# A gather table of two-pixel entries, turned from a centred frame, in a chip-wide deformable-convolution kernel

## The chip, the cores and the metric

The kernel runs as one program on the 8 NeuronCores of one Trainium2 chip. Each core computes the same thing for its own quarter of one of the two images (one image for cores 0 to 3, the other for cores 4 to 7), so all eight run the same instructions on different data. The metric is the device time in microseconds of the slowest core. TensorE is written PE below, VectorE DVE, ScalarE ACT, GpSimd POOL and SyncE SP.

## The reference, cut to what matters

The input is `x`, 2 images of 32 channels by 64 by 64. Layer 0 is an attention over four sampled points per pixel, a projection, a batch norm and a gelu; its result is added to `x`. Then the sum is normalised per image and channel (a group norm with one channel a group), and layer 1, a modulated deformable 3 by 3 convolution, runs on the normalised image:

```python
v = x + layer0(...)                       # residual
n = (v - mean) / sqrt(var + eps)          # per image and channel
offset = conv3x3(n, w_p); m = sigmoid(conv3x3(n, w_m))
p = offset + p_0 + p_n                    # 9 sampled points a pixel
x_off = sum over 4 corners of g_corner * gather(padded n, corner)
x_off = x_off * m
out = v + conv(x_off, w_conv, stride=3)   # one 32x32 matrix a tap
```

Each of the nine taps of a pixel is a bilinear sample of the padded image at a place that the data decides: two neighbouring columns in each of two neighbouring rows. The scale 1/sqrt(var + eps) and the mean are one number each per channel.

## The kernel before, in words

Layer 0 takes the first 112 us. Its windows are weighed by DVE and summed by PE; the change does not touch it. The second part, `layer1()` on each engine, is a chain of short stages:

- DVE adds layer 0's result to `x` (`add_layer0`) and takes statistics; PE shares them over the partitions (`combine(4, ...)`), DVE reads mean and variance (`aggregate`), POOL raises the variance to the power -1/2 (`invert`), and `finish_affine` (L1206) makes scale and shift.
- PE selects the core's own rows with their neighbours (`select_region`, three pieces, L783), DVE subtracts the mean and masks the border (`copy_region`, L1603). This region is only centred; its scale goes into the weights of the offset convolution (`scale_conv1`, L1611). `start_conv1` (L831) makes offsets and modulations, ACT copies them out (`copy_conv`), `end_conv1` (L846) turns them so that a partition is a pixel.
- DVE normalises the whole image of the core into a padded frame `xq` (`normalise`, L1219, and `normalise_edge`, L1227, for the row shared with the partition group above). A partition of `xq` holds one channel of one of four strips of image rows.
- Taps 0 to 2 are gathered. For this the frame is turned by PE transposes into rows (`make_rows`, L755): chunk `c` of nine is four transposes, one for each corner of the bilinear sample, into one of four PSUM banks (`table_bank`), and a copy by ACT (even chunks) or DVE (odd chunks) to `trow` (`copy_row`, L577 and L1595). SP sends `trow` to a DRAM table in four transfers (`SENT`, `send_rows`, L452) and three small ones for the last rows (`last_rows`, L415). An entry of the table is 128 numbers: the four corners of one place, 32 channels each. POOL waits for all seven transfers, then issues 24 indirect DMAs (`gather`, L511): for each of eight tiles of 128 pixels three gathers, one for each tap, of one entry a pixel. A tile's gathers wait for the arrival of the tile before.
- Taps 3 to 8 are interpolated densely. PE turns the frame into columns (`make_columns`, L771, copied by DVE's `copy_columns`), spreads the horizontal places (`spread_columns`, L1007, made into weights by ACT's `column_weights`, L687), and multiplies (`interpolate`, L1018); DVE weighs the rows and adds (`weigh_rows`, L1335). `row_weights` (L1313) and `corner_weights` (L1293) are the vertical and the corner weights of a group of four tiles.
- For each tile, DVE weighs the gathered corners (`weigh_corners`, L1469), then the rows of the next tile; PE turns the samples (`turn_samples`, L1039), ACT copies them, and `convolve_samples` (L1060) applies the tap matrices. SP stores the result.

Every engine has one queue, and the order in each is written out by hand. The order around the change on PE is, at the end of `layer1` for PE: `select_region(1)`, `select_region(2)`, `start_conv1(0)`, the wait for the normalised frame, `make_columns(0)`, `spread_columns(0, 0)`, the wait for the edge, `make_columns(1)`, `end_conv1(0)`, `make_rows([0, 1, 2, 3])`, `spread_columns(0, 1)`, `make_rows([4, 5])`, `make_columns(2)`, `spread_columns(0, 2)`, `make_rows([6, 7, 8])`, `make_columns(3)`, and then `interpolate`. A second group's places (`second_places`) are worked out by DVE in four pieces between the first tiles.

Of the kernel before, what the change touches and what calls it, by code (L numbers as in the profile page):

```python
# [4 lines left out]
ALU = mybir.AluOpType  # L5
# [8 lines left out]
P = 128  # L14
# [24 lines left out]
CHUNKS = list(range(PT))  # L39
SENT = [range(0, 2), range(2, 4), range(4, 6), range(6, PT)]  # L40
# [59 lines left out]
LATER = dict(conv_w1=4 * 32, above=P, grid0=12, conv_fold=27, rows=NG * TT, rows1=NG1 * TT, sel=SLOTS * C, grid1=27, grid2=27, w4=9 * C, steps1=WROWS, frame=REGION * WP, spread=SPREADS * P, wd0=C, wd=C, wd2=C,  # L100
# [12 lines left out]
def build(nc, x, conv_x, win_x, table_own, table_other, early, middle, later, columns, out):  # L113
    with ExitStack() as ctx:
# [10 lines left out]
        table1 = nc.dram_tensor("table1", [TAB, P], F32, kind="Internal").ap()  # L125
# [27 lines left out]
        wdsb = [later_of["wd0"], later_of["wd"], later_of["wd2"]]  # L153
# [15 lines left out]
        edge = sb("edge", [P, 2])  # L169
# [3 lines left out]
        trow = xc_all[:, 0:Q * PT * P].rearrange("p (q t w) -> p q t w", q=Q, t=PT)  # L173
# [113 lines left out]
        norm_xq = sem("norm_xq")  # L287
        edge_mm = sem("edge_mm")
# [37 lines left out]
        conv1_scaled = sem("conv1_scaled")  # L326
        spread_mm = sem("spread_mm")
# [78 lines left out]

        def column_rows(k):

            return xcol.rearrange("p (s r c) -> p r s c", s=SLOTS, c=C)[:, TT * k:TT * (k + 1), :, :]
# [5 lines left out]
        def last_rows(tab):  # L415

            at = ((Q - 1) * QFLAT + FULL * PT) * P
            return [(bass.AP(tab.tensor, FULL * PT * P, [[PT * P, 1], [QFLAT * P, Q], [1, REST * P]]),
                     trow[FULL:FULL + 1, :, 0:REST, :].rearrange("p q t w -> p q (t w)")),
                    (bass.AP(tab.tensor, at + REST * P, [[PT * P, 1], [1, (PT - REST) * P]]),  # L420
                     trow[FULL:FULL + 1, Q - 1, REST:PT, :].rearrange("p t w -> p (t w)")),
                    (bass.AP(tab.tensor, at + PT * P, [[PT * P, BELOW], [1, PT * P]]),
# [3 lines left out]
        def _(sp):  # L426
# [25 lines left out]
            def send_rows(tab, ts, done):  # L452

                n = len(ts) * P
                sp.dma_start(bass.AP(tab.tensor, ts.start * P, [[PT * P, FULL], [QFLAT * P, Q], [1, n]]),
                             trow[0:FULL, :, ts.start:ts.stop, :].rearrange("p q t w -> p q (t w)")).then_inc(done, 16)
# [23 lines left out]

            for ts in SENT:
                for k in range(2):
                    sp.wait_ge(rows_copied[k], len(range(k, ts.stop, 2)))
# [87 lines left out]
        def _(act):  # L571
# [5 lines left out]
            def copy_row(c):  # L577

                act.wait_ge(tab_mm, c + 1)
                nc.scalar.activation(trow[:, :, c, :].rearrange("p q (g c) -> p g q c", g=CORNERS),  # L580
                                     table_bank[c % len(table_bank)].rearrange("p (g q c) -> p g q c", g=CORNERS, q=Q),
                                     ACT.Copy).then_inc(rows_copied[0], 1)
# [73 lines left out]
            def layer1():  # L656
# [97 lines left out]
        def _(pe):  # L754
            def make_rows(chunks):  # L755

                for c in chunks:
                    if c >= len(table_bank):
                        pe.wait_ge(rows_copied[c % 2], (c - len(table_bank)) // 2 + 1)
                    for g in range(CORNERS):  # L760
                        a = g // 2 * WP + g % 2 + c
                        last = nc.tensor.transpose(table_bank[c % len(table_bank)][:, g * P:(g + 1) * P],
                                                   xq[:, 0, a:a + PT * (P - 1) + 1:PT], idn[:])
# [1075 lines left out]
```

## Time and profile before

| | us |
|---|---|
| median of 3 runs (lowest, highest) | 198.08 (196.95, 198.99) |
| the profiled execution, its own time | 198.7 |
| its span on its slowest core (core 6) | 196.9 |
| spans of the eight cores | 194.7 to 196.9 |
| DVE busy, PE busy, POOL busy over the span | 144.9, 154.6, 29.2 |

The span runs from the first to the last instruction of a core; the time of the execution has 1.8 us around it. Times below are microseconds from the start of core 6's span. A share of busy time says little here, because the stages have different limits: a stage has to be read by what its last work waited for. Matmuls are pipelined, and the ends of those rows are modelled. "Granted clock" is the share of TensorE's full speed that the chip allowed; 0.50 is 1.2 GHz and 1.00 is 2.4 GHz.

### The profile page before, as it was taken

Reading aid. Unit: us, or ns where it says so; the run is one execution under the profiler, and the core shown is the slowest. Engines: PE = TensorE matmul, PEld = TensorE weight load, DVE = VectorE, ACT = ScalarE, POOL = GpSimd, SP = SyncE. Lnnn points to the kernel's source line nnn. Section 1 sums busy time; section 2 is a strip of 40 time slices with the busy share of each in tenths; the row PEclk is TensorE's granted clock in tenths of the full one; section 3 lists DMA queues with packets and bytes.
Section 4 is the critical chain, followed back from the end, with each engine's and each line's share of the span. In section 5 each row is a group of like instructions: output and inputs, shape, how many; then the busy total and the mean of one; then the engine's idle time right before and its main releaser. Section 6 shows DMA issues by size and latency. Waiting matters only on the chain.

```text
span 196.9 us, 3188 instructions; the slowest of 8 cores (194.7 to 196.9 us)
## 1 busy us (share of the span) xinstructions
PE 154.6 (79%) x1298; PEld 98.7 (50%) x1299; DVE 144.9 (74%) x244; ACT 45.9 (23%) x94; POOL 29.2 (15%) x34
## 2 busy tenths in 40 slices
PE   7158885849999949997699847899886987699761
PEld 2132264537667844776697623368533343254441
DVE  0425999999988996899999157527594989998640
ACT  3004420510126201162011333036413420000100
POOL 2000000210000000000000011000035555565410
PEclk9756699996999988999789997579999999999998
DMA  6999999970000000000000000004721111111110
GB/s 164 229 316 311 347 326 325 338 269 6 0 0 3 0 0 0 5 4 0 3 0 0 3 2 0 0 3 129 238 93 30 40 40 43 37 29 42 30 43 23
DMA packets 7100, 17.09 MB, mean 87 GB/s; under 512 B 834, under 2 KB 3862, under 8 KB 6952
## 3 DMA queue, kind: packets, MB, share of 16 engines
q1 hardware_dynamic: 6024, 14.91, 23.7%
q0 software_dynamic: 768, 1.57, 2.9%
q10 hardware_dynamic: 288, 0.35, 0.9%
q8 instruction: 12, 0.20, 0.4%
q14 instruction: 8, 0.07, 0.1%
HBM read 14.49 MB, written 2.33 MB: 85 GB/s over the span
## 4 chain that ended last, share of the span: by engine, by line
PE 33%; DVE 28%; DMA 13%; issue 10%; POOL 9%; ACT 3%; SPq 2%; POOLq 0%; DVEq 0%
PE ps_x L915 16%; DVE wprod L1455 13%; DMA xc<-in_conv_x 6%; POOL got L515 5%; POOL win L515 4%; PE ps_pair L879 4%; DMA win<-table,idx 4%; DVE vprod L1430 3%; DMA got<-table,idx 3%; DVE vprod L1435 2%; PE ps_raw L1015 2%; PE ps_later L778 2%; DVE stats L1490 1%; PE ps_raw L793 1%; DVE wwgt L1441 1%
## 5 line engine op out<-in xcount | busy, mean ns | idle before, releaser
L915 PE MATMUL ps_x<-early,wprod 128*128 128x128 f32 (+1 forms) x448 | 57.6, 287 | 12.7 <-DVE wprod L1455 12.7
L915 PEld LDWEIGHTS ps_x<-early,wprod 128*128 128x128 f32 (+1 forms) x448 | 51.0, 141 | 22.7 <-issue 11.3
L1455 DVE TENSOR_TENSOR wprod<-win,wwgt 128x1600 f32<-128x1600 f32 x32 | 57.2, 1819 | 0.2
L625 ACT ACTIVATE ysumT<-ps_x 128x512 f32<-128x512 f32 x16 | 9.5, 596 | 55.1 <-PE ps_x L915 55.1
L509 POOL TENSOR_TENSOR aff<-mv,power 128x1 f32<-128x1 f32 x4 | 3.7, 935 | 117.0 <-DVE mv L1203 117.0
L515 POOL DMA_INDIRECT got<-table,idx x12 | 12.0, 998 | 30.9 <-DMA table<-xc 23.1
L879 PE MATMUL ps_pair<-xc,wscaled 128*32 128x512 f32 (+1 forms) x96 | 15.5, 753 | 1.2 <-DMA xc<-in_conv_x 1.2
L515 POOL DMA_INDIRECT win<-table,idx x12 | 12.1, 1009 | 10.5 <-DMA win<-table,idx 5.7
L1034 PE MATMUL ps_pair<-win 64*64 64x352 f32 x96 | 9.9, 481 | 2.9 <-DVE vprod L1348 1.3
L1034 PE MATMUL ps_later<-win 64*64 64x352 f32 x96 | 9.8, 477 | 0.7 <-DVE vprod L1348 0.5
L1047 PE MATMUL ps_x<-early,vprod 128*128 128x128 f32 x48 | 6.9, 280 | 3.0 <-DVE vlast L1356 2.7
L1047 PEld LDWEIGHTS ps_x<-early,vprod 128*128 128x128 f32 x48 | 5.2, 141 | 6.9 <-DVE vlast L1356 5.0
L1056 PE MATMUL ps_x<-early,prod 128*96 128x128 f32 x32 | 5.1, 281 | 4.1 <-DVE prod L1472 4.1
L1490 DVE BATCH_NORM_STATS2 stats<-raw_ahead 128x6 f32<-128x512 f32 x6 | 3.9, 687 | 4.9 <-DMA raw_ahead<-in_x 4.9
L1015 PE MATMUL ps_raw<-conv_out,later 128*128 128x512 f32 x12 | 7.3, 691 | 0.0
L1348 DVE TENSOR_TENSOR vprod<-ps_pair,rhat 128x704 f32<-128x704 f32 x8 | 7.1, 883 | 0.0
L1348 DVE TENSOR_TENSOR vprod<-ps_later,rhat 128x704 f32<-128x704 f32 x8 | 7.1, 882 | 0.0
L1430 DVE TENSOR_TENSOR vprod<-vprod 128x1600 f32<-128x1600 f32 (+1 forms) x4 | 6.9, 1716 | 0.0
L1034 PEld LDWEIGHTS ps_pair<-win 64*64 64x64 f32 x96 | 2.5, 131 | 8.6 <-DVE vprod L1348 3.9
L1356 DVE TENSOR_TENSOR vprod<-vprod 128x640 f32<-128x640 f32 x8 | 6.6, 825 | 0.3
L614 ACT ACTIVATE vprod<-vprod,early 128x128 f32<-128x128 f32 (+1 forms) x20 | 6.7, 496 | 0.3
L678 ACT ACTIVATE xc<-ps_x 128x384 f32<-128x384 f32 x4 | 2.0, 491 | 19.4 <-PE ps_x L1056 19.4
(177 smaller groups left out, 187.8 us busy)
## 6 DMA issues: line engine op xcount, KB each, us to landing
win<-in_win_x SPq DMA_DIRECT2D x6, 640.0 KB, 16.8
xc<-in_conv_x SPq DMA_DIRECT2D x1, 2112.0 KB, 19.1
win<-in_win_x SPq DMA_DIRECT2D x6, 320.0 KB, 19.4
table<-xc SPq DMA_DIRECT2D x3, 468.0 KB
xc<-in_conv_x SPq DMA_DIRECT2D x1, 1280.0 KB, 11.0
later<-in_later SPq DMA_DIRECT2D x2, 622.0 KB, 22.3
xc<-in_conv_x SPq DMA_DIRECT2D x1, 768.0 KB, 14.5
table<-xc SPq DMA_DIRECT2D x1, 702.0 KB
```

The lines of the kernel that those rows point to most:

```text
L515: pool.indirect_dma_start(into[t][:, s * P:(s + 1) * P], None, tab, bass.IndirectOffsetOnAxis(ap=idx[:, slot, k:k + 1], axis=0),).then_inc ...
L614: nc.scalar.activation(hat[:, 0:2 * n, s], rel[:, 0:2 * n], ACT.Abs, bias=step[:, SIDE - 1 - s:SIDE - s]).then_inc(hat_abs, 1)
L625: nc.scalar.activation(ysumT[:, c % SUMS, :], sum_bank[c % 2], ACT.Copy).then_inc(ysumT_copied, 1)
L879: last = nc.tensor.matmul(conv_bank[m][32 * j:32 * (j + 1), i0 * P:i1 * P], wscaled[0:P, b, dy, :], rows, start=(dy == 0), stop=(dy == 2))
L915: last = nc.tensor.matmul(sum_bank[c % 2][0:m, t * P:(t + 1) * P], wprod[r % WPRODS][:, at + a:at + a + m], idn[:], start=(q == 0), stop=( ...
L1015: last = nc.tensor.matmul(ps_raw[:, :], spr[:, k, :], conv_out[g % 2][:], start=True, stop=True)
L1034: nc.tensor.matmul(ps_dense[n % 2][W * r:W * (r + 1), h * GPIX:h * GPIX + WROWS * C], chat[g % 2][W * h:W * (h + 1), pair, t * P + W * r:t ...
L1047: nc.tensor.matmul(bank[:, P:2 * P], vprod[:, t % 2, r, :], idn[:], start=(r == 0), stop=(r == HALF - 1), is_transpose=True)
L1348: nc.vector.tensor_tensor(dst, ps_dense[n % 2][:].rearrange("p (d n) -> p d n", d=2)[:, :, 0:WROWS * C].rearrange("p d (w c) -> p d w c", ...
L1356: nc.vector.tensor_tensor(rows[:, t % 2, 0:half, :], rows[:, t % 2, 0:half, :], rows[:, t % 2, HALF:WROWS, :], ALU.add).then_inc(v_added, 1)
L1430: made["hats"] = mark(nc.vector.tensor_tensor(square, side[:, N:2 * N, :].unsqueeze(3).broadcast_to([P, N, SIDE, SIDE]), side[:, 0:N, :].u ...
L1455: nc.vector.tensor_tensor(wprod[r % WPRODS].rearrange("p (k n c) -> p k n c", k=PAIR, c=C), taps, wwgt[:, m % 2, w:w + PAIR * WIN].rearran ...
```

## The change

Three things are done together.

1. An entry of the table is now 64 numbers, the two vertical corners of one place (`ENTRY = 2 * C`). The index is worked out as before, now in units of 64 numbers, and each gather still writes 128 numbers a pixel: it reads the entry of its place and the next one, which is the neighbouring column. The order of the corner weights follows (`n x y` in place of `n y x`). A chunk needs two transposes in place of four; nine chunks are filled into PSUM in five fills (`FILLS`: one of one chunk, four of two), each copied at once. The table is sent in three transfers and three small ones.
2. The frame `xq` is centred only: ACT subtracts the mean (`remove_mean`) as soon as DVE has the negated mean (`minus_mean`, a new small operation in `aggregate`), and DVE does the edge in one operation (`centre_edge`). `normalise` and `normalise_edge` on DVE go. The scale goes into the tap matrices, which DVE scales once (`scale_taps`, a tile of 128 by 96); `convolve_samples` waits for it.
3. The order changes. On PE the rows are turned first: fills 0 and 1 before `start_conv1(0)`, fills 2 to 4 behind it, then `end_conv1(0)`, and only then the columns and the spreads. On ACT `remove_mean` and the first row copy come first, and the three `column_weights` follow the last row copy. On DVE the two row copies come ahead of `coordinates`, and the four column copies are spread among the index, corner and row weights.

```diff
-SENT = [range(0, 2), range(2, 4), range(4, 6), range(6, PT)]
+ENTRY = 2 * C
+FILLS = [[0], [1, 2], [3, 4], [5, 6], [7, 8]]
+SENT = [range(0, 3), range(3, 7), range(7, PT)]
...
+            def remove_mean():
+                act.wait_ge(pads_zero, PADS["xq"])
+                act.wait_ge(added, 2)
+                act.wait_ge(mean_known, 1)
+                nc.scalar.activation(inside(0), pixels(0), ACT.Identity, bias=minus_mean[:, 0:1]).then_inc(norm_xq, 1)
...
+                remove_mean()
+                copy_row(0)
                 copy_conv(NS, 0, conv_raw, conv_sb, NS)
-                column_weights(0, 0, 0)
-                copy_row(0)
                 copy_row(2)
-                column_weights(0, 0, 1)
+                copy_row(4)
                 sigmoids(0, 0)
-                copy_row(4)
-                column_weights(0, 0, 2)
-                copy_row(6)
-                copy_row(8)
+                for n in range(SPREADS):
+                    column_weights(0, 0, n)
...
+            def make_rows(m):
+                bank = table_bank[m % len(table_bank)]
+                if m >= len(table_bank):
+                    pe.wait_ge(rows_copied[m % 2], (m - len(table_bank)) // 2 + 1)
+                for n, c in enumerate(FILLS[m]):
+                    for dy in range(2):
+                        a, at = dy * WP + c, (2 * n + dy) * P
+                        last = nc.tensor.transpose(bank[:, at:at + P], xq[:, 0, a:a + PT * (P - 1) + 1:PT], idn[:])
+                last.then_inc(tab_mm, 1)
...
+                pe.wait_ge(norm_xq, 1)
+                pe.wait_ge(edge_in, 1)
+                make_rows(0)
+                make_rows(1)
                 start_conv1(0)
-                pe.wait_ge(norm_xq, 1)
+                for m in range(2, len(FILLS)):
+                    make_rows(m)
+                end_conv1(0)
                 make_columns(0)
                 spread_columns(0, 0)
-                pe.wait_ge(edge_in, 1)
                 make_columns(1)
-                end_conv1(0)
-                make_rows([0, 1, 2, 3])
+                make_columns(2)
                 spread_columns(0, 1)
-                make_rows([4, 5])
-                make_columns(2)
+                make_columns(3)
                 spread_columns(0, 2)
-                make_rows([6, 7, 8])
-                make_columns(3)
...
             def aggregate(n, col, bank):
...
+                if n == 4:
+                    nc.vector.tensor_scalar(minus_mean[:], mv[:, col, 0:1], -1.0, None, ALU.mult).then_inc(mean_known, 1)
...
-            def normalise(l, b):
...
+            def centre_edge():
+                dve.wait_ge(edge_mm, 1)
                 dve.wait_ge(pads_zero, PADS["xq"])
...
+                nc.vector.tensor_scalar(xq[:, 0, 1:1 + W], later_stats[:, GPIX // 2:GPIX // 2 + W], mv[:, 0, 0:1],
+                                        inner[:, 0:1], ALU.subtract, ALU.mult).then_inc(edge_in, 1)
...
+                corners = "p (n x y) -> p n y x" if l else "p (n y x) -> p n y x"
...
+                def scale_taps():
+                    w = later_of["taps"]
+                    nc.vector.tensor_scalar(w, w, aff[:, 0, 0:1], None, ALU.mult).then_inc(taps_scaled, 1)
...
                 aggregate(4, 0, later_stats)
+                centre_edge()
                 copy_region(0)
                 copy_region(1)
                 finish_affine(4, 0)
                 scale_conv1()
                 copy_region(2)
-                normalise(1, 0)
-                normalise_edge(0)
-                copy_columns(0)
-                copy_columns(1)
-                coordinates(1, 0, 0, NS, usual)
                 copy_row(1)
                 copy_row(3)
+                coordinates(1, 0, 0, NS, usual)
                 indices(1, 0, NS, usual)
-                copy_row(5)
+                copy_columns(0)
+                scale_taps()
+                copy_columns(1)
+                corner_weights(1, 0, NS, usual)
                 copy_columns(2)
-                copy_row(7)
+                row_weights(0)
                 copy_columns(3)
-                corner_weights(1, 0, NS, usual)
-                row_weights(0)
```

## Rows read from the trace of the kernel before

**Rows 1.** Chain of waits, from the region to the first gather: start, length, what.

```profile
121.34 1.48 PE ps_later L793 x8
...
125.07 0.64 DVE xn L1607
125.75 1.93 PE ps_raw L842 x6
127.68 1.48 PE ps_later L778 x16
...
130.83 0.81 PE ps_later L778 x16
131.64 1.00 PE ps_o L851 x8
132.65 0.99 PE ps_pair L762 x8
...
137.16 1.07 PE ps_raw L1015 x2
...
138.25 0.61 ACT win L690
...
138.88 0.63 ACT win L692
...
139.89 0.60 ACT xc L580
...
142.94 1.84 DMA table<-xc
...
144.84 0.84 issue
145.69 0.69 POOL got L515
```

**Rows 2.** The same chain at its end: last gather's landing, last corner weighing.

```profile
187.20 2.69 DMA win<-table,idx
...
189.99 0.57 DVE prod L1472
```

**Rows 3.** By stage: us; PE, PEld, DVE, ACT, POOL busy; granted clock, DMA share, GB/s.

```profile
132.40:145.70 13.30, 11.62 (x111) 7.92 (x111) 9.58 (x26) 5.92 (x11) 0.01 (x1) 1.00 0.51 165
145.70:190.00 44.30, 35.90 (x329) 18.11 (x328) 35.74 (x66) 7.41 (x15) 24.08 (x24) 1.00 0.14 38
```

**Rows 4.** Timeline of DVE: start, length, line, operation, idle before it.

```profile
132.69 0.18 DVE L1245 TENSOR_REDUCE off<-ps_o 128x1 f32<-128x24 f32 x1 [0.44 <-PE ps_o L851]
...
133.74 0.69 DVE L1598 COPY xc<-ps_pair 128x512 f32<-128x512 f32 x1 [0.28 <-PE ps_pair L762]
...
136.06 0.17 DVE L1281 TENSOR_TENSOR idx<-rowidx,flo 128x12 uint32<-128x12 f32 x1
...
140.45 0.56 DVE L1593 COPY win<-ps_later 128x384 f32<-128x384 f32 x1 [0.60 <-PE ps_later L778]
...
140.93 0.17 DVE L1298 TENSOR_TENSOR frac<-pos,flo 128x24 f32<-128x24 f32 x1
...
143.54 0.89 DVE L1348 TENSOR_TENSOR vprod<-ps_pair,rhat 128x704 f32<-128x704 f32 x1
...
151.08 0.56 DVE L1472 TENSOR_TENSOR prod<-got,wgt 128x384 f32<-128x384 f32 x1 [2.74 <-DMA got<-table,idx]
...
159.30 0.89 DVE L1348 TENSOR_TENSOR vlast<-ps_pair,rhat 128x704 f32<-128x704 f32 x1 [0.68 <-PE ps_pair L1034]
...
168.51 0.56 DVE L1472 TENSOR_TENSOR prod<-got,wgt 128x384 f32<-128x384 f32 x1
...
172.99 0.56 DVE L1472 TENSOR_TENSOR prod<-win,wgt 128x384 f32<-128x384 f32 x1
```

**Rows 5.** The microsecond in which the granted clock rises (columns as in rows 3).

```profile
130.00:131.00 1.00, 1.00 (x8) 0.24 (x8) 0.00 (x0) 0.13 (x1) 0.00 (x0) 0.82 0.00 0
```

**Rows 6.** The gathers of the first group: ns shortest/median/longest.

```profile
L515 POOL DMA_INDIRECT got<-table,idx x12: 940/944/1211, 145.7 to 164.6; - x12
```

More of the change, by code:

```diff
@@ L99 @@
 MIDDLE = dict(fold_proj=P, rooms=2 * 2 * MOST, lows=2 * 2 * MOST)
-LATER = dict(conv_w1=4 * 32, above=P, grid0=12, conv_fold=27, rows=NG * TT, rows1=NG1 * TT, sel=SLOTS * C, grid1=27, grid2=27, w4=9 * C, steps1=WROWS, frame=REGION * WP, spread=SPREADS * P, wd0=C, wd=C, wd2=C,
+LATER = dict(conv_w1=4 * 32, above=P, grid0=12, conv_fold=27, rows=NG * TT, rows1=NG1 * TT, sel=SLOTS * C, grid1=27, grid2=27, w4=9 * C, steps1=WROWS, frame=REGION * WP, spread=SPREADS * P, taps=BLOCKS1 * C,
              gamma=1, beta=1, bias1=1, inner=1)
@@ L152, in build @@
         w4sb = later_of["w4"].rearrange("p (s n) -> p s n", s=9)
-        wdsb = [later_of["wd0"], later_of["wd"], later_of["wd2"]]
+        wdsb = [later_of["taps"][:, s * C:(s + 1) * C] for s in range(BLOCKS1)]
         gam = later_of["gamma"]
@@ L168, in build @@
         aff = sb("aff", [P, 3, 2])
-        edge = sb("edge", [P, 2])
+        minus_mean = sb("minus_mean", [P, 1])
         xc_all = sb("xc", [P, B * XROWS0 * W])
         xc = xc_all[:].rearrange("p (b n) -> p b n", b=B)
-        trow = xc_all[:, 0:Q * PT * P].rearrange("p (q t w) -> p q t w", q=Q, t=PT)
+        trow = xc_all[:, 0:Q * PT * ENTRY].rearrange("p (q t w) -> p q t w", q=Q, t=PT)
         win_all = sb("win", [P, B * WLONG])
@@ L287, in build @@
         norm_xq = sem("norm_xq")
+        mean_known = sem("mean_known")
         edge_mm = sem("edge_mm")
@@ L326, in build @@
         conv1_scaled = sem("conv1_scaled")
+        taps_scaled = sem("taps_scaled")
         spread_mm = sem("spread_mm")
@@ L452, in send_rows @@
             def send_rows(tab, ts, done):
-                n = len(ts) * P
-                sp.dma_start(bass.AP(tab.tensor, ts.start * P, [[PT * P, FULL], [QFLAT * P, Q], [1, n]]),
+                n = len(ts) * ENTRY
+                sp.dma_start(bass.AP(tab.tensor, ts.start * ENTRY, [[PT * ENTRY, FULL], [QFLAT * ENTRY, Q], [1, n]]),
                              trow[0:FULL, :, ts.start:ts.stop, :].rearrange("p q t w -> p q (t w)")).then_inc(done, 16)
@@ L481, in _ @@
             for ts in SENT:
+                fills = sum(fill[0] < ts.stop for fill in FILLS)
                 for k in range(2):
-                    sp.wait_ge(rows_copied[k], len(range(k, ts.stop, 2)))
+                    sp.wait_ge(rows_copied[k], len(range(k, fills, 2)))
                 send_rows(table1, ts, tab_out)
@@ L574, in _, with copy_row @@
             act.dma_start(middle_sb[:], middle).then_inc(middle_in, 16)
[L577 to L582, printed above, removed]
+            def copy_row(m):
+                act.wait_ge(tab_mm, m + 1)
+                nc.scalar.activation(row_entries(m), row_bank(m), ACT.Copy).then_inc(rows_copied[0], 1)
+            def remove_mean():
[3 more added lines that the diff above has]
+                nc.scalar.activation(inside(0), pixels(0), ACT.Identity, bias=minus_mean[:, 0:1]).then_inc(norm_xq, 1)
             def copy_conv(n, k, made, copied, n_turned=None, N=CONV1):
@@ L754, in _ @@
         def _(pe):
[L755 to L763, printed above, removed]
-                    last.then_inc(tab_mm, 1)
+            def make_rows(m):
[7 more added lines that the diff above has]
+                last.then_inc(tab_mm, 1)
             def keep_warm(n, bank):
@@ L1025, in interpolate @@
                             pe.wait_ge(xcol_in, TT)
-                            pe.wait_ge(rows_copied[0], len(range(0, PT, 2)))
-                            pe.wait_ge(rows_copied[1], len(range(1, PT, 2)))
+                            pe.wait_ge(rows_copied[0], len(range(0, len(FILLS), 2)))
+                            pe.wait_ge(rows_copied[1], len(range(1, len(FILLS), 2)))
                     if n >= 2:
@@ L1786, in _lay_out @@
                  grid1=grid1, grid2=grid2, rows=rows, rows1=rows1, sel=sel, rooms=rooms, lows=rooms - (H - 1), steps=np.broadcast_to(steps, (P, SIDE)), steps1=steps1, frame=frame,
-                 spread=spread, conv_fold=conv_fold, w4=w4, wd0=wd0, wd=wd, wd2=wd2,
+                 spread=spread, conv_fold=conv_fold, w4=w4, taps=np.concatenate([wd0, wd, wd2], 1),
                  gamma=around(f["L0_conv_bn_gamma"]), beta=around(f["L0_conv_bn_beta"]),
```

39 lines of the change are left out of this document (18 added, 21 removed).

## The prediction, on record before the change was run

> **What bounds the kernel now.** I read the profile in three steps. First the chain of waits backward from the end. Its last piece of VectorE is the weighing of the last gathered corners at 189.99, and that follows the landing of the last gather at 187.20 + 2.69 = 189.89 [rows 2]. Before it the chain goes through the 24 gathers to the first at 145.69, and that waited for the table: nine chunks of PE transposes, the last row copy (139.89 + 0.60), the transfers, which land at 142.94 + 1.84 = 144.78, and 0.9 of waking [rows 1]. Then the stages: in the last 44.3 us POOL is busy for 24.08 but VectorE for 35.74 and PE for 35.90 [rows 3], so the gathers set the end while two other engines have about 8.5 us to spare. Last the timeline of VectorE, to see where that spare time lies: 2.74 us of it stand as one wait for a gather, ahead of the first weighing [rows 4]. The gathers run as a chain by themselves, 189.89 - 145.69 = 44.2 us from first issue to last landing, whatever the other engines do.
>
> So two chains run side by side from the region (125.07) to the end: the **table chain** (rows, table, 24 gathers) and the **VectorE chain** (offsets, columns, spreads, then eight tiles of row weighing). The table chain is the longer now. The change shortens it a good deal and the other a little; the question is where they cross.
>
> **The table chain after.** PE ends the region at 125.05, as before, and then transposes. A transpose costs 0.99/8 = 0.124 at granted clock 1.00 [rows 1]. The clock rises from its lower level, 0.50, at about 130.4 (0.82 is granted over the microsecond from 130 [rows 5]); before that, 16 column matmuls take 1.48 against 0.81 after it, 1.83 times as long [rows 1]; so a transpose ahead of the rise is put at 0.23. Fills 0 and 1 are 6 transposes, 1.4: 126.4. The offset convolution, 1.93 [rows 1], keeps its place on the slow clock and ends at 128.35. Of the 12 transposes left some 9 fit in the 2.0 until the clock rises and 3 take 0.4: 130.75. In all 18 go (36 to 18), and no spread or column stands between any more. The last copy of a fill is as wide as before, 0.60: 131.35. Then the tail: before, 144.78 - 140.49 = 4.3 from the last copy to the landing, with 702 KB sent behind it; after, the second transfer (468 KB) and the third (234 KB) are released within half a microsecond of each other, so again about 702 KB are waited for. I leave 4.3 and 0.9 of waking: first gather at 136.55, 9.1 earlier. The indices are ready by then (below). With 44.2 the last gather lands at 180.75.
>
> What this needs ahead of 125.05 is off the path. ACT's pass over 128x1024 isn't in the trace. ACT's 128x512 took 0.61 [rows 1], so twice that, 1.2, is the upper end and 0.6 the lower; I take 1.2. It starts once the mean is negated, some 0.4 after PE has shared the statistics and begun the rest of the region (121.34 [rows 1]), and ends near 123.0, covered by the region selection for 2 us more; without that cover it would cost its excess in full on both chains. ACT has only the first row copy and the convolution's copy queued behind it, neither possible earlier. The new small VectorE operations (negated mean, edge) delay POOL's power and the convolution's scaling by about 0.5, under the same cover: the last region piece reaches VectorE only at 125.07. The big normalising pass leaves VectorE. SP issues six transfers in place of seven, POOL's queue is the same. Behind PE's new wait (frame and edge) stand the convolution and everything else, so it is the one to look at first if this goes wrong.
>
> **The VectorE chain after.** `end_conv1` starts at 130.75 rather than 131.64 and takes 1.0 [rows 1]: 131.75. On PE four column groups (0.81) and three spreads (1.07) follow [rows 1], 6.45: 138.2. ACT makes the last weights from the last spread, 0.61 + 0.63 [rows 1]: 139.45. The first interpolation and its hand-over cost about 0.95 (estimate: two column groups' worth): 140.4. VectorE itself is ready sooner: coordinates and indices are at most 136.23 - 132.69 less two row copies of 0.69, 2.15; four column copies of 0.56; the tap scaling, at most another 0.56; corner and row weights 143.54 - 140.93 = 2.6 [rows 4]; 7.55, so 139.3. The indices are there by 134, before the table. The first pair is thus weighed at **140.4** in place of 143.54, 3.1 earlier.
>
> From there VectorE paces. A tile without a wait is 172.99 - 168.51 = 4.48 [rows 4]; eight are 35.85. The second group's places are 2.15 + 2.6. Three tiny operations are 0.6. The third pair of the first tile now stands behind the second convolution on PE, 0.6. Since the waits for gathers vanish, VectorE runs into PE, which must turn one tile before it interpolates the last pair of the next: the longest such idle shown is 0.68 [rows 4]. Between 0 and 0.68 I take 0.3 a tile, 2.1 over seven, nearer to the quiet tile because most tiles have no spread between. Sum 43.9; the last tile's own weighing (about 0.5) lies after the point compared, so it begins at 140.4 + 43.4 = **183.8**, against 189.99. The gathers, done at 180.75, are 3 us ahead: hidden. What follows the last weighing doesn't change. Gain **6.2**.
>
> The profiled execution took 198.7 (span 196.9 and 1.8 around it), 0.6 over the median of 198.08; I take the gain from the median: **191.9**. With idles of 0 or 0.68 a tile the gain is 8.3 or 3.5: 189.8 to 194.6.
>
> A rule speaks against counting on the gathers at all. In the last stage VectorE is busy for 35.74 and POOL for 24.08 [rows 3]. The Trainium skill, "Perfetto Trace Analysis", section "Identifying the Most-Contended Engine", says that the engine with the highest occupancy is to be improved first. By that VectorE is the bound already, nothing of its work there is taken away, and only its earlier start would count: 3.1. The 2.74 of idle in front of its first weighing [rows 4] speaks for more.
>
> **The rivals.**
> - *VectorE's start alone counts.* The 3.1 is all, since PE's share (35.90 of 44.3 busy [rows 3]) turns the freed waits into new ones. For it: both engines are over 80% busy and each waits for the other. Against: the wait for gathers is on VectorE's own timeline. Time 195.0.
> - *The gathers still end last.* VectorE keeps up (idles 0, and small operations slip between), and the end follows 180.75: gain 9.1, 189.0. Against: eight quiet tiles and the places alone already reach 181.7.
> - *Slower: a gather becomes two.* The one mechanism is a pixel's two entries being moved as two blocks, so that POOL writes 256 descriptions in place of 128. The trace shows 0.94 for one gather [rows 6]. Doubled, each of the 24 costs 0.94 more, 22.6: last landing 203.3, 13.4 later than now, time 211.5. It decides from (189.89 - 180.75)/24 = 0.38 a gather; between 0.30 and 0.45 the time is the old one. For it: the row length of the table and the length read now differ, which no row here shows. Against: number of indices and bytes a gather are unchanged, and each reads one contiguous run.
>
> **How the numbers follow.** Forecast 0.62, VectorE's start alone 0.13, gathers last 0.10, a longer gather 0.15, of which 0.08 near the break-even and 0.07 beyond. Faster by over 1% (under 196.1; 1% is about what a measurement of this kernel can tell from no change) then 0.85, same 0.08, slower 0.07. The range reaches from 188.9, which takes in the gathers' case, to 195.4, which takes in the case of the start alone; it leaves out the longer gathers and the edges, some 0.2.
>
> **What would show it.** In the changed profile: the frame centred by 123 and PE turning rows from 125 on; 18 transposes; the last row copy near 131.4; first gather near 136.5, gathers at 0.94 each and 44 us in all; first interpolated pair near 140.4; VectorE without waits for gathers in its last four tiles, its idle named by PE, and over 85% busy there; the chain of waits ending through VectorE and PE rather than POOL. It is wrong if the gathers' period grows past 5.5 a tile, if the frame makes PE wait after the region, or if VectorE's tiles take over 5 us each.

## The result, and the profile after

The changed kernel takes **191.44 us** (median of four runs, 191.12 to 192.54) against 198.0 for the kernel before on the same chip: a ratio of 0.970, 95% interval 0.965 to 0.975. Seven further runs, taken later, gave 191.12 (190.37 to 193.38) against 198.36, a ratio of 0.965 (0.962 to 0.968). The ratios leave out slow executions, in which one half of the chip ran over 1% longer than the other at a lower clock or the time lay over 1.5% above the fastest. The profiled execution of the changed kernel took 191.47.

First the spans of the cores (core, span, mean granted clock), three of eight:

```profile
core 2: 189.6 us, clock 0.924
core 3: 186.4 us, clock 0.924
core 7: 186.8 us, clock 0.922
```

Before, the cores lay between 194.7 and 196.9; now they lie between 186.4 and 189.6. In this pair of profiles the median core gained more (8.5 us) than the slowest (7.3), and the time 6.6 to 7.2. That difference comes back below.

The timeline of the slowest core, 2 (start, length, engine, line, operation; in brackets the idle time ahead of it and what ended it):

```profile
122.11 1.15 ACT L600 ACTIVATE xq<-raw_ahead,minus_mean 128x1024 f32<-128x1024 f32 x1 [2.23 <-DVE minus_mean L1220]
127.82 0.60 ACT L593 ACTIVATE xc<-ps_pair 128x512 f32<-128x512 f32 x1 [0.33 <-PE ps_pair L779]
133.75 1.29 POOL L528 DMA_INDIRECT got<-table,idx  x1 [10.81 <-DMA table<-xc]
137.17 0.89 DVE L1361 TENSOR_TENSOR vprod<-ps_pair,rhat 128x704 f32<-128x704 f32 x1 [1.74 <-PE ps_pair L1050]
142.38 0.59 DVE L1485 TENSOR_TENSOR prod<-got,wgt 128x384 f32<-128x384 f32 x1
176.31 0.95 POOL L528 DMA_INDIRECT win<-table,idx  x1 [0.31 <-issue]
180.80 0.55 DVE L1485 TENSOR_TENSOR prod<-win,wgt 128x384 f32<-128x384 f32 x1
```

In order: the centring of the frame, the last row copy, the first gather, the first interpolated pair, the first corner weighing, the last gather, the last corner weighing. The first corner weighing has no wait; in the kernel before it waited 2.74 [rows 4]. The waits of VectorE in the stage (waited for: us in total, times, longest):

```profile
DVE vlast L1361 <- PE ps_later L1050: 2.9, 4, 1.5
DVE vlast L1361 <- PE ps_pair L1050: 2.1, 4, 0.8
DVE vprod L1361 <- PE ps_pair L1050: 1.7, 1, 1.7
```

All name TensorE, none a transfer; a fourth wait, of 0.2, names no engine. The chain of waits agrees; this is the page's line of shares:

```profile
PE 56%; DVE 28%; DMA 6%; issue 4%; ACT 3%; SPq 0%; POOL 0%; DVEq 0%
```

and this the chain itself on core 2, from the end of the region on (start, length, what):

```profile
123.08 1.23 PE ps_raw L809 x15
124.31 0.89 PE ps_pair L779 x6
125.20 0.99 PE ps_raw L858 x8
126.19 1.12 PE ps_x L779 x8
127.31 0.47 PE ps_pair L779 x4
...
134.90 0.61 ACT win L708
...
135.53 0.64 ACT win L710
...
136.21 0.82 PE ps_pair L1050 x8
```

POOL has left the chain; it ran through the gathers before [rows 2]. Now it goes from the region through 18 transposes, columns, spreads and the last weights to the first interpolation.

Since the cores start their second part at different moments, the kernels are compared from one event that none of them changes: VectorE's reading of the batch norm's statistics at the end of layer 0, near 115 us. Medians over the eight cores, in us after it, and the stage from the start of the first pair to the end of the last corner weighing, taken core by core (for the last four kernels of the table only cores 0 to 3; why is said at those runs):

| kernel | first gather | first pair | last corners | stage | time |
|---|---|---|---|---|---|
| before | 28.0 | 25.7 | 73.8 | 47.5 | 198.0 |
| changed | 18.7 | 22.1 | 64.8 | 43.1 | 191.44 |
| changed, again | 18.8 | 22.1 | 65.5 | 43.4 | 191.12 |
| 4.4 of fills before the gathers | 22.6 | 22.3 | 67.5 | 45.2 | 194.29 |
| order of before | 25.0 | 23.8 | 71.0 | 47.3 | 196.82 |
| entries of four corners | 22.5 | 23.7 | 68.5 | 44.8 | 194.53 |
| scale in the frame (two kernels alike) | 19.9, 20.3 | 23.1, 23.6 | 66.2, 66.3 | 42.9, 43.0 | 191.06, 191.51 |
| additions left out | 19.1 | 22.2 | 65.3 | 43.5 | 191.15 |
| last pair on TensorE | 18.5 | 21.6 | 65.3 | 43.8 | 191.12 |
| unchained | 17.8 to 19.0 | 21.2 to 22.1 | 63.8 to 64.7 | 42.6 | – |
| unchained, additions left out | 18.2 to 19.0 | 21.2 to 22.2 | 59.6 to 60.7 | 38.4 | – |
| unchained, last pair on TensorE | 18.7 to 20.2 | 22.1 to 23.6 | 63.9 to 65.4 | 41.8 | – |
| before, unchained | 27.1 to 28.1 | 24.6 to 25.8 | 69.1 to 70.6 | 44.6 | – |

### The profile page after: what moved, and what is told of

Read it like the earlier page. It is cut to its first block, busy times and chain, and to the rows that moved or that the text cites. A ratio compares the mean times of both kernels' runs of the same rounds, so it can differ in the third digit from the quotient of the medians.

```text
span 189.6 us, 3153 instructions; the slowest of 8 cores (186.4 to 189.6 us)
## 1 busy us (share of the span) xinstructions
PE 153.4 (81%) x1280; PEld 100.2 (53%) x1281; DVE 142.7 (75%) x242; ACT 46.1 (24%) x93; POOL 30.4 (16%) x34
## 3 DMA queue, kind: packets, MB, share of 16 engines
HBM read 14.49 MB, written 1.23 MB: 83 GB/s over the span
## 4 chain that ended last, share of the span: by engine, by line
PE 56%; DVE 28%; DMA 6%; issue 4%; ACT 3%; SPq 0%; POOL 0%; DVEq 0%
PE ps_x L931 22%; DVE wprod L1468 10%; DMA xc<-in_conv_x 6%; PE ps_pair L895 4%; PE ps_pair L1050 4%; PE ps_later L1050 3%; PE ps_raw L1031 3%; PE ps_x L1063 3%; DVE vlast L1361 3%; DVE vprod L1443 3%; PE ps_later L794 2%; PE ps_x L1072 2%; DVE vprod L1448 1%; PE ps_x L1066 1%; PE ps_raw L858 1%
## 5 line engine op out<-in xcount | busy, mean ns | idle before, releaser
L931 PE MATMUL ps_x<-early,wprod 128*128 128x128 f32 (+1 forms) x448 | 61.6, 299 | 10.8 <-DVE wprod L1468 10.4
L931 PEld LDWEIGHTS ps_x<-early,wprod 128*128 128x128 f32 (+1 forms) x448 | 54.6, 148 | 20.3 <-issue 10.1
L528 POOL DMA_INDIRECT got<-table,idx x12 | 13.0, 1084 | 19.1 <-DMA table<-xc 10.8
L895 PE MATMUL ps_pair<-xc,wscaled 128*32 128x512 f32 (+1 forms) x96 | 13.1, 646 | 0.6 <-DMA xc<-in_conv_x 0.6
L1063 PE MATMUL ps_x<-early,vprod 128*128 128x128 f32 x48 | 7.4, 295 | 4.1 <-DVE vlast L1369 3.0
L1031 PE MATMUL ps_raw<-conv_out,later 128*128 128x512 f32 x12 | 6.8, 644 | 0.0
## 6 DMA issues: line engine op xcount, KB each, us to landing
later<-in_later SPq DMA_DIRECT2D x2, 622.0 KB, 23.6
```

The source lines that it names most:

```text
L528: pool.indirect_dma_start(into[t][:, s * P:(s + 1) * P], None, tab, bass.IndirectOffsetOnAxis(ap=idx[:, slot, k:k + 1], axis=0),).then_inc ...
L895: last = nc.tensor.matmul(conv_bank[m][32 * j:32 * (j + 1), i0 * P:i1 * P], wscaled[0:P, b, dy, :], rows, start=(dy == 0), stop=(dy == 2))
L931: last = nc.tensor.matmul(sum_bank[c % 2][0:m, t * P:(t + 1) * P], wprod[r % WPRODS][:, at + a:at + a + m], idn[:], start=(q == 0), stop=( ...
L1031: last = nc.tensor.matmul(ps_raw[:, :], spr[:, k, :], conv_out[g % 2][:], start=True, stop=True)
L1063: nc.tensor.matmul(bank[:, P:2 * P], vprod[:, t % 2, r, :], idn[:], start=(r == 0), stop=(r == HALF - 1), is_transpose=True)
```

## The experiments

### The gathers alone, later

Four fills of a tile that nobody reads, on POOL between the table's landing and the first gather:

```diff
                 pool.wait_ge(tab_out, 16 * SENDS)
+                for k in range(4):
+                    nc.gpsimd.memset(late[:, k, :], 0.0)
```

> The changed kernel with four fills of 128x1224 on POOL (1.12 us each, 4.5 in all) between the table's landing and the first gather. Theory: VectorE, with PE, paces from its first interpolated pair, and the gathers are ahead of it by a margin of 0.3 to 3.4 us, core by core; so only the part beyond the margin shows, 1.5 to 3.5 us: 193 to 195, and VectorE waits for gathers again. Rival, the gathers still end last: all 4.5 show, 195.9. Rival, only VectorE's earlier start counts: nothing shows, 191.4.

194.29 us (193.73 to 194.75), a ratio of 0.976 (0.971 to 0.982); the kernel before took 198.85 on the chip of this run and the next three. On its slowest core, 4, the fills:

```profile
135.16 4.44 POOL L568 MEMSET late<- 128x1224 f32 x4 [11.15 <-DMA table<-xc]
```

and the first of VectorE's waits:

```profile
DVE prod L1488 <- DMA win<-table,idx: 3.0, 4, 1.2
```

The first pair stands where it stood (22.3 after the statistics against 22.1), nothing of VectorE's work was touched, the first gather comes 3.8 to 4.0 later, and of this 2.0 to 2.7 reach the last corner weighing (against the two profiles of the changed kernel). So the early start of the gathers is worth something by itself, and they are nearer to the end than they look in the changed kernel's waits.

### The parts of the change, one undone at a time

The order of before, with the rest of the change kept (on PE; ACT and VectorE accordingly):

```diff
-                make_rows(0)
-                make_rows(1)
                 start_conv1(0)
-                for m in range(2, len(FILLS)):
-                    make_rows(m)
-                end_conv1(0)
                 make_columns(0)
                 spread_columns(0, 0)
...
+                end_conv1(0)
+                for m in (0, 1, 2):
+                    make_rows(m)
                 spread_columns(0, 1)
+                make_rows(3)
```

> The changed kernel with two-corner entries and the centred frame, but the order of before on PE, ACT and VectorE (columns and spreads between the row fills). Theory: the order carries most of the gain; the last row copy comes some 7 us later than with the change (only the 18 transposes are saved against before, 2.2 us), the gathers end last again, 195.5 to 197. Rival, the halved table carries the gain: 192 to 193.5.

196.82 (195.59 to 197.28), a ratio of 0.988 (0.982 to 0.994). The first gather comes 6.3 us later than in the changed kernel and the waits of before are back, on the slowest core:

```profile
DVE prod L1486 <- DMA win<-table,idx: 3.4, 4, 1.3
DVE prod L1486 <- DMA got<-table,idx: 2.9, 1, 2.9
```

The last corner weighing is 5.5 to 6.2 later, so the order carries most of the gain. With it undone, the halved table and the early frame still bring the first gather 3.0 forward from before, and the time down by 2.0.

Entries of four corners as before, 36 transposes and nine copies, with the new order and the centred frame kept:

```diff
-ENTRY = 2 * C
-FILLS = [[0], [1, 2], [3, 4], [5, 6], [7, 8]]
+ENTRY = 4 * C
+FILLS = [[c] for c in range(PT)]
```

> The order and the centred frame of the change, with the four-corner entries of before (36 transposes, nine copies, four transfers). Theory: 18 transposes more cost PE 2.2 us ahead of the columns, and the last row copy about 3 us; part of that is under the gathers' margin; 2 to 3 us slower than the change, 193.5 to 194.5. Rival, the halved table carries the gain: back near 197.

194.53 (194.42 to 195.9), a ratio of 0.979 (0.973 to 0.985). The other 18 transposes and four more copies make the first gather 3.7 later, the first pair 1.6 and the last corner weighing 3.0 to 3.7. By the ratios, order and entries undone cost 1.8 to 2.3 and 0.9 to 1.4 points of the 3.0 to 3.5 that the change gains. Without the new order VectorE waits for the last landing on all eight cores, without the new entries on six of them.

### The scale in the frame

ACT's pass applies scale and shift, and so waits for the scale; VectorE's edge likewise; the taps are multiplied by 1:

```diff
-                nc.scalar.activation(inside(0), pixels(0), ACT.Identity, bias=minus_mean[:, 0:1]).then_inc(norm_xq, 1)
+                act.wait_ge(affine, AFFINE[1, 0])
+                nc.scalar.activation(inside(0), pixels(0), ACT.Identity, bias=aff[:, 0, 1:2], scale=aff[:, 0, 0:1]).then_inc(norm_xq, 1)
```

> The changed kernel with the scale applied to the frame again (by ACT's pass, which then waits for scale and shift, and by VectorE on the edge after them); the tap matrices are not scaled. Theory: the frame is ready about 1.5 us later and PE waits for it after the region, which shifts both chains: 0.8 to 1.5 us slower, 192.2 to 193. Rival, the centring is hidden anyway: no change, 191.4.

191.06 (190.97 to 191.14), a ratio of 0.960 (0.955 to 0.965): the expectation missed, nothing was lost. Yet in the table above the first gather, the first pair and the last corners stand 0.7 to 1.6 us later. So it ran once more beside the changed kernel.

> The changed kernel again, beside the three runs that follow on the same chip, so that they can be set against it without the 0.9 us by which the kernel before differed from one group of runs to the next. Every theory expects 191.4 us within 0.8, a ratio of 0.970.

> The frame is scaled as well as centred again, the filter taps of the convolution are not; all else is as changed. The earlier run gave 191.06 us, no more than the changed kernel's 191.44 had been, though its profile shows the first gather 1.3 us and the last corner weighing 1.4 us later after the statistics (medians of the cores). Theory that the step is worth what these rows show and that the two groups of runs were not comparable: 0.8 to 1.5 us slower than the changed kernel beside it. Rival, that the later start comes back after the last corner weighing: the two within 0.5 us.

191.12 (190.37 to 193.38) and 191.51 (191.3 to 191.7), ratios of 0.965 (0.962 to 0.968) and 0.966 (0.964 to 0.968): no difference that this measures. A part of the reason stands in the chain of single cores. Core 6, the slowest in both of these profiles, first of the changed kernel, then with the scale in the frame (end of the region, first transposes):

```profile
123.89 2.21 PE ps_raw L809 x15
126.10 1.07 PE ps_pair L779 x6
```

```profile
124.17 2.21 PE ps_raw L810 x15
126.38 1.09 PE ps_pair L780 x6
```

and core 7 with the scale in the frame, where the region was done early and the chain goes through ACT's pass:

```profile
123.86 1.25 ACT xq L601
...
125.16 0.96 PE ps_pair L780 x6
```

On core 6 TensorE ran the region at a granted clock of 0.50 (its 15 matmuls took 2.21, against 1.23 on core 2 above). The region then ends so late that the scaled frame, some 2 us later than the centred one, is ready all the same. On a core with the full clock it comes 0.6 to 1.2 us after the region's end, and TensorE waits for it.

This alone doesn't explain the time. In the first profile of the scaled frame six of eight cores had the full clock there, and one of them, core 6, was the slowest of all (189.1). Its region ended near 125.2, and its chain goes through ACT's pass as well:

```profile
124.89 1.25 ACT xq L601
...
126.19 0.96 PE ps_pair L780 x6
```

So the later start reached the core that sets the time, and why the time is no longer for it stays open. Over all executions the median core is 0.1 to 0.75 us longer with the scaled frame (187.75 and 187.8 against 187.05 and 187.65), less than the rows above. The rival had the size right and the reason wrong: nothing comes back after the last weighing (the way from there to the end is 6.7 in both, by the medians).

### What paces the stage now

VectorE's additions of the weighed rows left out, all but one element of each:

```diff
-                    nc.vector.tensor_tensor(rows[:, t % 2, 0:half, :], rows[:, t % 2, 0:half, :],
-                                            rows[:, t % 2, HALF:WROWS, :], ALU.add).then_inc(v_added, 1)
+                    nc.vector.tensor_tensor(rows[:, t % 2, 0:1, 0:1], rows[:, t % 2, 0:1, 0:1],
+                                            rows[:, t % 2, HALF:HALF + 1, 0:1], ALU.add).then_inc(v_added, 1)
```

> Leaves out VectorE's additions of the weighed rows (all but one element of each of the 12 in the stage of the last 8 tiles, 10.5 us of VectorE there); the sums are then incomplete. Theory, VectorE paces the stage after the change and the gathers stand right behind it: the last corner weighing comes 1 to 2.5 us earlier and then waits for a gather's landing, the trace shows waits of VectorE for got or win, and the time falls by 1 to 2.5 us. Rival, the gathers already end last: no change, within 0.5. Rival, VectorE alone paces with nothing close behind it: 6 to 8 us faster. Rival, TensorE's transposes and interpolations pace: under 0.5, with VectorE waiting for TensorE where it waited for nothing.

One run of the four took 188.08, the three others 191.0 to 191.5 (the changed kernel beside it 191.12), so the time decides nothing; the profile does. VectorE lost 8 us of work on every core (its additions take 2.5 in all and not 10.5) and waits instead; the slowest core, 2:

```profile
DVE prod L1485 <- DMA win<-table,idx: 8.6, 4, 3.3
```

The stage falls to 40.5 to 41.5 on three cores and is 43.3 to 45.1 on the five others, and it follows the chain of gathers, which took 40.9 to 41.7 there and 43.8 to 46.0 here, from the first issue to the end of the last. So the waits that my theory expected are there, but the gain is on three cores of eight only. On the other five the chain of gathers was itself some 1.5 us longer than in the changed kernel (42.1 to 44.6 on the sixteen cores of its two profiles), as one or two of its waits for a landing took about 3 us in place of 1.8; why is open. So the first rival, that the gathers end last, fits the time, and only in part the reason.

The other way to relieve VectorE, at TensorE's expense:

```diff
-                    for r in range(0, HALF, 2):
+                    for r in (0, WROWS - 1, 2, 4, 6, 8):
+                        n = min(2, WROWS - r)
...
-                for rows in (vprod, vlast):
+                for rows in (vprod,):
```

> The two halves of a tile's last pair of rows are no longer added by VectorE (8 additions of 0.48 us, 3.9 us in all) but by TensorE, which turns both halves into the same bank: 6 transposes in place of 3, 24 more at about 0.27 us, 6.5 us. Theory, VectorE paces: 0.8 to 2 us faster, then held by the gathers. Rival, TensorE paces: 2 to 4 us slower. If the two pace each other tile by tile, each waiting for the other: within 1 us either way.

191.12 (190.46 to 192.14), a ratio of 0.964 (0.961 to 0.967): no difference, as the last of the three expectations said. VectorE waits for gathers again (2.7 us on the slowest core), and on all eight cores the last corner weighing ends 2.1 to 2.7 us after the last gather's end, about the landing (1.8) and the weighing itself (0.55).

### The chain of gathers taken apart

Each tile's gathers wait on POOL for the landing of the tile before. Without that wait, in the changed kernel, then with the additions left out or the last pair on TensorE as above, and in the kernel before:

```diff
-                        if t or g:
-                            pool.wait_ge(arrived[1 + g][t - 1] if t else arrived[g][TT - 1], 16 * GT)
                         gather(table1, GT, g, t, arrived[1 + g][t], got1[g])
```

> As changed, but a tile's gathers no longer wait for the landing of those of the tile before (seven waits of 1.7 to 3.3 us on GpSimd; each tile has its own space for them), so that the gathers end some 15 us earlier. In the profiles of the changed kernel VectorE waited for a gather on two of sixteen cores, for 1.0 and 0.7 us. Theory, VectorE and TensorE pace the stage and the gathers stand right behind them: within 0.7 us of the changed kernel (191.1 on the chip before this one, a ratio of 0.965), at most 1 us faster. Rival, the gathers still end last on the slowest cores: 1 to 3 us faster. Rival, gathers that are issued without a pause get into each other's way or into VectorE's: slower, with gathers of over 1.3 us or VectorE's operations longer than 0.89 and 0.56 us.

> As the kernel above, and VectorE's additions of the weighed rows left out, all but one element of each (10.5 us of VectorE; the sums are incomplete). With the gathers chained, leaving them out changed nothing (191.15 us), and VectorE waited 4 to 9 us for gathers. Theory, two paces stood nearly level, the gathers' chain and VectorE's work: with both shortened 4 to 7 us faster than the changed kernel, 184 to 187 us, TensorE (36.7 us of 43 in the stage) then being the next. Rival, TensorE's chain of interpolations and transposes paces already: under 1 us.

> As the first kernel of this group, and the halves of a tile's last pair of rows added by TensorE (24 more transposes, 6.5 us) and not by VectorE (3.9 us less). With the gathers chained this changed nothing (191.12 us), and VectorE waited 1.7 to 2.7 us for gathers. Theory, VectorE paces once the gathers are out of the way: 1 to 2.5 us faster than the first kernel of this group, which would be the best of all. Rival, TensorE, with 43 us of work in a stage of 43 us, paces: 0 to 3 us slower than the first kernel of this group.

> The kernel before, with the same seven waits of the gathers taken out. It tells apart the two ways in which the earlier first gather pays. Theory: the chain of gathers was the bound of before, and 2.9 us for the first landing and 2.3 to 3.9 us for later ones is what VectorE waited for it; the later ones go, the first stays: 2.3 to 3.9 us faster than before, 194.5 to 196 us, so that the change's remaining 3.5 to 5 us are the earlier start of VectorE's stage and the first gather. Rival, the start of VectorE counts alone (3.1 us of the forecast): 194.2 or less, as all that the gathers cost would be gone. Rival, the gathers were hidden behind VectorE in the kernel before too: no change, 198.

All four were slower: 208.93 (207.5 to 210.96), 206.16, 209.0 and 217.83 us, against 198.45 for the kernel before on the same chip. The spans of the first show where:

```profile
core 0: 188.4 us, clock 0.923
core 2: 183.9 us, clock 0.926
core 4: 204.0 us, clock 0.908
core 7: 207.5 us, clock 0.860
```

In every run of all four the median of cores 4 to 7 lies 17 to 23 us above that of cores 0 to 3. On core 7 VectorE stands still in the middle of the stage, and the profile names no engine for it:

```profile
138.75 0.89 DVE L1359 TENSOR_TENSOR vprod<-ps_later,rhat 128x704 f32<-128x704 f32 x1 [0.40 <-PE ps_later L1048]
146.92 0.89 DVE L1359 TENSOR_TENSOR vlast<-ps_pair,rhat 128x704 f32<-128x704 f32 x1 [7.28 <-remote]
```

Four such gaps of 3.0 to 7.3 us fall while gathers are being issued one behind the other, or up to 3.4 us after; PE shows idle time of up to 4.6 us put down to nothing at all. The gathers themselves stay at 0.94 to 1.58. What it is that stalls, and why only cores 4 to 7, these runs don't show. As times of a kernel the four are the third outcome that the first expectation names, slower, but not by either of its signs: gathers and VectorE's operations keep their lengths.

Cores 0 to 3 show no such gap, and on them the question can be read. There the stage of the changed kernel is 42.6 us without the chain, the same to 0.1 on four cores, against 42.6 to 44.7 on the sixteen cores of its two profiles: 42.6 is the pace of VectorE with TensorE. What the changed kernel has beyond it is not all the chain of gathers. On two of the sixteen cores VectorE waits for the last landing, 0.7 and 1.0; on five it stands 0.2 to 1.9 us without an engine named, as on core 7 above; the rest are longer waits for TensorE. Here are the longer of those two landings (core 0 of the second profile) and the longest of those gaps (core 3 of the first):

```profile
181.08 0.56 DVE L1485 TENSOR_TENSOR prod<-win,wgt 128x384 f32<-128x384 f32 x1 [1.01 <-DMA win<-table,idx]
```

```profile
165.07 0.28 DVE L1668 TENSOR_REDUCE off_top<-ps_raw 1x1 f32<-1x128 f32 x1 [1.85 <-remote]
```

Leaving the additions out as well takes the stage to 38.4, so of 8 us off VectorE only 4.2 come out, and then TensorE is busy for nearly all of it (core 0, busy times in a window: PE, PEld, DVE, ACT, POOL, then granted clock):

```profile
137.00:176.00 39.00, 36.48 (x352) 19.38 (x349) 30.19 (x68) 8.21 (x16) 20.94 (x22) 1.00 0.15 40
```

With the last pair on TensorE it is 41.8, 0.8 shorter than without, so by the stage of these cores neither the theory (1 to 2.5 faster) nor its rival holds. And the kernel before has 44.6 in place of 47.5: the later waits for gathers are gone and the first one stays, as expected (core 0):

```profile
DVE prod L1470 <- DMA got<-table,idx: 2.6, 1, 2.6
```

## Why the prediction came out as it did, point by point

Predicted 191.9 with a range of 188.9 to 195.4, measured 191.44. The mechanism is the one forecast, but several terms were off, some in opposite directions, and two steps failed.

- **The gathers bound the kernel before.** Shown: without their chain the stage of the kernel before shrinks by 2.9 us on cores 0 to 3 with nothing else altered, and the first landing is still waited for. The rule that the prediction weighed against this (the Trainium skill, "Perfetto Trace Analysis", section "Identifying the Most-Contended Engine") led to 195.0; the trace disagrees with it here: VectorE was busier than POOL in the stage [rows 3], and yet taking waits out of POOL alone was worth these 2.9. In the changed kernel, too, a later start of POOL alone cost 2.0 to 2.7 us.
- **Order and half table bring the first gather 9.1 forward.** 9.3 by the medians. The path there was a little different. The prediction kept TensorE at a clock of 0.50 until 130.4; on a core with that slow clock in the second profile of the changed kernel (core 6), it was back at 1.00 by 127, the fills and the convolution took 3.65 us from the end of the region in place of 5.7, and the region ended half a us later. From the last row copy to the first gather it took 5.3, with 5.2 predicted.
- **ACT's pass, 1.2, hidden under the region.** 1.15, ready 1 us before the region ends on core 2. Where the clock was at 0.50 in the region it could have come 2 us later.
- **The first pair 3.1 earlier.** 3.65 by the medians; on cores with the slow clock (cores 1 and 6 before, core 1 after) 5.0, from 28.55 to 23.56. This term was too small; the rows point to the same clock, which came back sooner, and no run tests it.
- **The stage from there in 43.4.** Predicted to the start of the last weighing, so 43.95 to its end; 43.1 and 43.4 measured. VectorE did run into TensorE, and more than forecast: its waits for it after the first pair are 3.5 to 5.0 us on the eight cores of the first profile, with 2.1 put in. The rest of the stage, put at 41.8, took 38.8 to 39.1; the tile of 4.48 that was called free of waits has one of 0.22 for TensorE in it (at 170.89). So the size of this term came out by two errors that nearly cancel.
- **"The gathers, done at 180.75, are 3 us ahead: hidden."** This step failed. The chain of gathers had its length (45.1 on core 2 with 44.2 predicted), but VectorE's side came early by more than was forecast, so the two run nearly level. On two of eight cores of the second profile VectorE waits for the last landing; on the eight cores of the kernel with the last pair on TensorE, where VectorE has some 4 us less to do, it waits for it everywhere and nothing is gained; and taking 8 us from VectorE gains on three cores of eight. The rival "the gathers still end last" was given 0.10; it was half true.
- **"What follows the last weighing doesn't change."** This failed too, by little on most cores. From the end of the last corner weighing to the end of the span the median went from 6.3 to 6.6 and 6.7, and on the slowest core of the first profile, core 2, it is 8.2. Its chain and its clock there (window, length, busy times of the five engines, then granted clock) say why:

```profile
180.94 1.40 PE ps_x L1063 x6
182.34 0.64 PE ps_x L1066 x3
182.98 0.85 PE ps_x L1072 x4
```

```profile
178.00:180.00 2.00, 0.64 (x12) 0.37 (x8) 1.23 (x2) 0.00 (x0) 0.00 (x0) 1.00 0.19 53
180.00:182.00 2.00, 1.06 (x6) 1.06 (x7) 1.35 (x3) 0.00 (x0) 0.00 (x0) 0.78 0.01 4
182.00:184.00 2.00, 2.00 (x11) 1.58 (x10) 0.00 (x0) 0.13 (x1) 0.00 (x0) 0.50 0.00 0
```

The same six transposes took 0.84 a tile earlier (at 175.28). TensorE was idle for more than half of 178 to 180, behind VectorE, and then its granted clock fell to 0.50. The second profile has it on core 7 (8.2 us), which isn't the slowest there, and the kernel before had it on core 0 (7.1), which wasn't either.

**The sum.** At the last corner weighing the gain is 9.0 by the medians of the first profile and 8.4 by those of the second, and not 6.2; 0.4 of it goes in the tail. The time gained 6.6 and 7.2. Some of this difference is the profile of the kernel before, which is a long one: the median of its cores is 195.7, while over its 18 executions beside the runs with the chain of gathers kept it is 194.4 to 194.5. On the chip of the second profile, over 11 executions of the kernel before and 7 of the changed one, the median core went from 194.5 to 187.65 and the slowest from 196.5 to 189.3, which is 6.9 and 7.2. So 6.2 was short by 0.4 to 1.0. Part of its nearness is luck: the first pair came earlier than forecast, the stage was put together from two errors, and the tail cost something where nothing was put in. In the first profile the tail is 1.6 of the 1.9 us by which core 2 lies above the next core; that this loss is the clock is read from one core's rows, and no experiment took it away.

Of the signs of being wrong one was met by the letter: the gathers' period is 5.5 to 5.7 a tile, where "past 5.5" was named. But on core 6 of the kernel before it was 5.5 already, so this sign could not tell the cases apart.

The slower rival, a gather that becomes two, did not happen: gathers still take 0.94 to 0.95 for the most part, with entries of 64 numbers.

## What to carry to other kernels

When the last of two parallel chains is shortened, the gain ends where the other chain stands, so both have to be forecast with equal care, and an error in the one that isn't attacked decides how much slack the other has. On several cores the time is a maximum, and it can hide what single cores show: the scale in the frame came about 1 us later by the medians of two profiles, and the time didn't show it. A wait that looks idle (for a landing, between gathers) should be taken out in an experiment, not on paper: without it half the chip lost 17 to 23 us.

## What the runs showed of the hardware

- **Gathers without the wait between tiles stall cores 4 to 7.** Issued 0.3 us apart, without the pause of 1.7 to 2.8 after every third, they cost these cores 17 to 23 us (medians) in each of four kernels, in gaps of 3 to 7 us on VectorE in the one read above, and cores 0 to 3 show none. All these runs are on one chip. With the wait, gaps of the same kind of up to 1.9 us stand on five of sixteen cores, on either half. Open: the cause.
- **A gather's issue stretches when it begins during an addition of VectorE.** Most take 0.94; one that begins while VectorE adds with both inputs in SBUF takes up to 1.59:

```profile
163.79 0.83 DVE L1369 TENSOR_TENSOR vprod<-vprod 128x640 f32<-128x640 f32 x1
...
163.85 1.59 POOL L528 DMA_INDIRECT win<-table,idx  x1 [0.30 <-issue]
```

It goes by which comes first. In the two profiles of the changed kernel 78 gathers begin during an addition of 128x640, and 39 of them take over 1.35; 58 begin ahead of one and overlap it, and none takes over 0.95. In the kernel before only six begin so, and the longest of all its gathers is 1.31; with the additions left out it is 1.31 too. The Trainium skill, "SBUF — State Buffer", section "Who interferes with whom", says that a VectorE instruction with two SBUF inputs contends with a GpSimd instruction that reads SBUF (a gather reads its indices there); the trace agrees, with 0.65 us for one gather. The issues of a core's 24 gathers sum to 24.3 to 25.8 us, against 24.1 to 24.6 before, 0.75 more by the means.
